# A wait in front of GpSimd's subtraction of layer 2's values, in a four-layer graph attention kernel

## The chip, the core and the metric

The kernel runs on one core of a Trainium2 chip. The metric is the device time of one execution in microseconds; the number given for a kernel is the median of its runs. A core has five engines that work through queues of their own and meet only at semaphores: TensorE (PE, its weight loads PEld), VectorE (DVE), ScalarE (ACT), GpSimd (POOL) and SyncE (SP), which here issues the DMAs.

## The reference, cut to what matters

128 graphs of 128 nodes with 512 features pass through four graph attention layers. Each of the first three has this form (layer 2, the one in which the moved instruction lies, mixes the normalised input itself and has its projection only in the scores):

```
h = max(layernorm(x), 0)
f1, f2 = h @ v1, h @ v2                      # two dots per node
attn = softmax(where(adj, leaky(f1[:, None] + f2[None, :]), -inf))
x = x + elu(attn @ h)                        # layer 2; layers 0 and 1: attn @ (h @ W)
```

Layer 3 is a double layer with four heads and a 1024-wide middle. All data are fp32; the larger products are made in three passes from a "hi" and a "lo" part of each operand (hi·hi, hi·lo, lo·hi), where lo = value - hi.

## The kernel before, in words

A graph fills the 128 partitions, so every tile is 128 rows by 512 features (or 128x128 for scores). The weights stay in SBUF. The work is a software pipeline over graphs: `in_turns` calls, on each engine, a function `turn(g0, ..., g7)`, in which g0 is the graph that enters in this turn and g2 the one that entered two turns ago. A turn holds the pieces of all graphs in flight, in an order that is written out by hand for each engine. An engine works strictly in that order; a semaphore wait holds everything behind it on that engine. `g.count()` is the value that a semaphore has once graph g is done, and `g.count(back=-2)` the value for the graph two behind g, that is g0 when g is g2. There are 128 + 7 turns.

The pieces around the change, all in one turn:

- ScalarE: normalises g0 (L790 writes `h0`), copies g2's normalised tile as its hi part (L793, `val_hi2[:] = h2`), exponentials of g2's scores (L797), Prelu of g1's score row (L801), a mask copy (L809), scales g2's attention by its reciprocal (L813, `attn2_done`), g1's exponentials (L817), Prelu of g0's score row (L821), hi part of g2's transposed attention (L825), g1's attention (L829, `attn1_done`).
- VectorE: the two dots of g0 (L1372 `dots0a`, L1376 `dots0b`, each reads `h0` and a 128x512 tile of broadcast weights, both in SBUF, and writes its sum by an accumulator read), the reciprocal of g2's sums (L1380, `recip2_done`), the masked maximum of g1 (L1385), the output sum of g5 (L1396: a PSUM bank, a column of factors and a tile in SBUF), g1's reciprocal (L1159) and the lo part of g2's attention (L1163).
- TensorE: among the products of layer 3 (L476 to L478, 128x512 each) stand transposes: L547 (g2's score row), L561 (g1's), L571 (g0's, waits for `dots0b_done`), L575 (g2's attention, waits for `attn2_done`), L588 (g1's attention, waits for `attn1_done`), and then g2's mix (L490 to L492), which waits for `att2_lo_done` and `val2_lo_done`. L618 are the four transposes of layer 3's attention, L625 that of layer 4's row.
- GpSimd: small steps of the layer norms; then the lo part of g2's values (L1076: `val_lo2 = h2 - val_hi2`, three SBUF tiles, waits for `val2_hi_done`); then g4's attention times its reciprocals (L1088, waits for `recip3_done`). L1043 spreads layer 3's score rows, L1092 and L1106 add tiles. GpSimd issues no DMA.

The first turns also load the weights and split them into hi and lo.

Of the kernel before, what the change touches and what calls it, by code (L numbers as in the profile page):

```python
# [65 lines left out]
def gat_layers_kernel(nc, x, adj, w0, a0, w1, a1, wfc, afc, w3, as3, ad3, b3, w4, as4, ad4, b4,  # L66
# [9 lines left out]
    with ExitStack() as ctx:  # L76
# [6 lines left out]
        def sem(name):  # L83
            return ctx.enter_context(nc.semaphore(name))
# [144 lines left out]
        dots0b_done = sem("dots0b_done")  # L229
# [740 lines left out]
        def _(pool):  # L970
            def turn(g0, g1, g2, g3, g4, g5, g6, g7):
# [101 lines left out]

                if g2:
                    pool.wait_ge(val2_hi_done, g2.count())
                    pool.tensor_tensor(val_lo2[:], h2[:], val_hi2[:].bitcast(F32), ALU.subtract).then_inc(val2_lo_done, 1)  # L1076

                if g0 and g0.first:
# [38 lines left out]
                if g0 and g0.first:  # L1117
                    pool.wait_ge(pool_setup_done, 5)
                    pool.tensor_tensor(w_lo[1][:, 3, :], att3[:].rearrange("p h n -> p (h n)"), w_hi[1][:, 3, :].bitcast(F32), ALU.subtract).then_inc(pool_setup_done, 1)

            in_turns(B, turn)

        @block.vector
# [307 lines left out]
```

## Time and profile before

| | |
|---|---|
| median of 3 runs | 3303.39 us (3303.27 to 3304.97) |
| profiled execution | 3304.32 us, its span 3302.5 us |
| TensorE busy | 3194.0 us, 97% |
| VectorE busy | 2768.2 us, 84% |
| ScalarE busy | 2512.0 us, 76% |
| GpSimd busy | 1662.8 us, 50% |
| mean granted TensorE clock | 0.988 |

Busy is the time in which an engine has an instruction in work, over the span of the profiled execution; stretches of full-size matmuls are pipelined, so that a new one starts every 0.233 us though each is shown with about 0.4 us.

### The profile page before, as it was taken

The numbers are of one execution on the slowest core, as the hardware profiler recorded it, in microseconds if no ns is written. First come the engines' busy times: TensorE is split into PE (matmuls) and PEld (weight loads), VectorE is DVE, ScalarE is ACT, GpSimd is POOL, SyncE is SP. The second block draws the span as 40 slices with busy tenths as digits, with TensorE's granted clock in tenths as the row PEclk, the third lists the DMA queues.
The fourth block names the chain that finished last, engine by engine and source line by source line (L and its number), as shares of the span: only waits on it lengthen the run. The fifth ranks groups of instructions, "written<-read, shape, count | busy, mean of one in ns | idle before, by whom it ended". The sixth has DMA issues, their size and how long they took to land.

```text
span 3302.5 us, 55578 instructions
## 1 busy us (share of the span) xinstructions
PE 3194.0 (97%) x17312; PEld 2624.6 (79%) x17312; DVE 2768.2 (84%) x8429; ACT 2512.0 (76%) x6552; POOL 1662.8 (50%) x2967
## 2 busy tenths in 40 slices
PE   3899999999999999999999999999999999999997
PEld 2688888888888888888888888888888888888886
DVE  6788888888888888888888888888888888888885
ACT  3677777777777777777777777777777777777774
POOL 5455455455545545545545545554554554554552
PEclk7999999999999999999999999999999999999998
DMA  3000000000000000000000000000000000000000
GB/s 126 26 23 26 23 27 26 23 26 26 23 26 23 26 26 23 26 26 23 26 23 26 26 23 26 25 23 27 23 26 27 23 26 27 22 26 23 26 19 17
DMA packets 60070, 88.90 MB, mean 27 GB/s; under 512 B 6624, under 2 KB 23136, under 8 KB 59776
## 3 DMA queue, kind: packets, MB, share of 16 engines
q1 hardware_dynamic: 59776, 85.35, 8.1%
q8 instruction: 139, 2.28, 0.3%
q14 instruction: 155, 1.27, 0.1%
HBM read 51.77 MB, written 33.55 MB: 26 GB/s over the span
## 4 chain that ended last, share of the span: by engine, by line
PE 80%; DVE 8%; ACT 6%; issue 4%; POOL 1%; DMA 0%; DVEq 0%; SPq 0%; ACTq 0%
PE ps_bank L476 17%; PE ps_bank L478 17%; PE ps_bank L477 17%; PE ps_bank L680 4%; PE ps_bank L601 4%; PE ps_bank L669 3%; PE ps_bank L612 3%; DVE sb_junk_b L1376 3%; ACT sb_h L790 3%; DVE sb_junk_a L1372 3%; PE ps_bank L497 2%; PE ps_bank L491 2%; PE ps_bank L490 2%; PE ps_bank L492 2%; PE ps_bank L660 2%
## 5 line engine op out<-in xcount | busy, mean ns | idle before, releaser
L1076 POOL TENSOR_TENSOR sb_val_lo<-sb_h,sb_val_hi 128x512 fp32r<-128x512 f32 x128 | 164.6, 1286 | 540.9 <-ACT sb_val_hi L793 540.9
L476 PE MATMUL ps_bank<-sb_w_hi,sb_hT_hi 128*128 128x512 f32 x1024 | 421.5, 412 | 0.0
L476 PE MATMUL ps_bank<-sb_w_hi,sb_mix_hi 128*128 128x512 f32 x1024 | 417.1, 407 | 2.0 <-DVE sb_mix_lo L1211 1.5
L478 PE MATMUL ps_bank<-sb_w_hi,sb_mix_lo 128*128 128x512 f32 x1024 | 406.4, 397 | 0.0
L477 PE MATMUL ps_bank<-sb_w_lo,sb_mix_hi 128*128 128x512 f32 x1024 | 404.9, 395 | 0.0
L478 PE MATMUL ps_bank<-sb_w_hi,sb_hT_lo 128*128 128x512 f32 x1024 | 404.9, 395 | 0.0
L477 PE MATMUL ps_bank<-sb_w_lo,sb_hT_hi 128*128 128x512 f32 x1024 | 403.4, 394 | 0.0
L1092 POOL TENSOR_TENSOR sb_h<-sb_x,sb_h 128x512 f32<-128x512 f32 x128 | 164.5, 1285 | 281.0 <-ACT sb_h L853 281.0
L1088 POOL TENSOR_TENSOR sb_sc<-sb_sc,sb_rc 128x512 f32<-128x512 f32 x128 | 133.4, 1042 | 331.1 <-DVE sb_rc L1172 331.1
L897 ACT ACTIVATE sb_h<-ps_bank 128x512 f32<-128x512 f32 x128 | 76.5, 598 | 248.0 <-PE ps_bank L478 248.0
L476 PE MATMUL ps_bank<-sb_w_hi,sb_h_hi_b 128*128 128x512 f32 x512 | 234.8, 459 | 0.0
L478 PEld LDWEIGHTS ps_bank<-sb_w_hi,sb_mix_lo 128*128 128x128 f32 x1024 | 192.5, 188 | 47.6
L478 PEld LDWEIGHTS ps_bank<-sb_w_hi,sb_hT_lo 128*128 128x128 f32 x1024 | 192.4, 188 | 45.5
L476 PEld LDWEIGHTS ps_bank<-sb_w_hi,sb_mix_hi 128*128 128x128 f32 x1024 | 193.0, 189 | 43.1 <-DVE sb_mix_lo L1211 1.8
L477 PEld LDWEIGHTS ps_bank<-sb_w_lo,sb_mix_hi 128*128 128x128 f32 x1024 | 193.0, 189 | 41.2
L1275 DVE SCALAR_TENSOR_TENSOR sb_x<-ps_bank,sb_h 128x512 f32<-128x512 f32 x128 | 88.6, 692 | 160.0 <-POOL sb_h L1006 160.0
L477 PEld LDWEIGHTS ps_bank<-sb_w_lo,sb_hT_hi 128*128 128x128 f32 x1024 | 193.6, 189 | 34.1
L1376 DVE CUSTOM_DVE_ANT_0 sb_junk_b<-sb_h,sb_v_b 128x512 f32<-128x512 f32 x128 | 212.6, 1661 | 4.4
L476 PEld LDWEIGHTS ps_bank<-sb_w_hi,sb_hT_hi 128*128 128x128 f32 x1024 | 193.8, 189 | 28.3
L476 PE MATMUL ps_bank<-sb_w_hi,sb_h_hi_a 128*128 128x512 f32 x512 | 213.6, 417 | 2.3 <-DVE sb_h_lo_a L1336 2.3
L478 PE MATMUL ps_bank<-sb_w_hi,sb_h_lo_a 128*128 128x512 f32 x512 | 203.3, 397 | 0.0
L477 PE MATMUL ps_bank<-sb_w_lo,sb_h_hi_a 128*128 128x512 f32 x512 | 203.1, 397 | 0.0
(246 smaller groups left out, 10698.9 us busy)
## 6 DMA issues: line engine op xcount, KB each, us to landing
sb_x<-in_x SPq DMA_DIRECT2D x128, 256.0 KB, 2.6
out<-sb_x SPq DMA_DIRECT2D x128, 256.0 KB, 2.0
sb_adj_i<-in_adj SPq DMA_DIRECT2D x128, 64.0 KB, 2.0
sb_x<-in_w SPq DMA_DIRECT2D x3, 1024.0 KB, 5.7
sb_sc<-in_w SPq DMA_DIRECT2D x3, 256.0 KB, 6.2
sb_att<-in_w SPq DMA_DIRECT2D x3, 256.0 KB, 6.7
sb_val3a<-in_w SPq DMA_DIRECT2D x3, 256.0 KB, 5.9
sb_val3b<-in_w SPq DMA_DIRECT2D x3, 256.0 KB, 6.1
```

The source lines that it names most:

```text
L476: pe.matmul(dst[:], a, wh[:, k, q * F:(q + 1) * F], start=(k == 0), stop=False)
L477: pe.matmul(dst[:], a, wl[:, k, q * F:(q + 1) * F], start=False, stop=False)
L478: return pe.matmul(dst[:], b, wh[:, k, q * F:(q + 1) * F], start=False, stop=(k == n - 1))
L601: mm = pe.matmul(ps_mixT1[:, c * P:(c + 1) * P], h1[:, c * P:(c + 1) * P], att1[:], start=True, stop=True)
L612: mm = pe.matmul(ps_mixT0[:, c * P:(c + 1) * P], h0[:, c * P:(c + 1) * P], sc0[:], start=True, stop=True)
L669: mm = pe.matmul(ps_mix3b[:, f * P:(f + 1) * P], val3b[:, f * P:(f + 1) * P], att3[:, 2 + f // 2, :], start=True, stop=True)
L680: mm = pe.matmul(ps_mix3a[:, f * P:(f + 1) * P], val3a[:, f * P:(f + 1) * P], att3[:, 0 + f // 2, :], start=True, stop=True)
L790: act.activation(h0[:], x0[:, g0.slot, :], ACT.Relu, scale=rstd0[:, g0.slot, :], bias=nm0[:, g0.slot, :]).then_inc(norm0_done, 1)
L1076: pool.tensor_tensor(val_lo2[:], h2[:], val_hi2[:].bitcast(F32), ALU.subtract).then_inc(val2_lo_done, 1)
L1088: pool.tensor_tensor(sc3[:], sc3[:], rc3[:, g3.slot, :].rearrange("p (h o) -> p h o", o=1).broadcast_to([P, H, P]), ALU.mult).then_inc(att ...
L1092: pool.tensor_tensor(h2[:], x2[:, g2.slot, :], h2[:], ALU.add).then_inc(resid2_done, 1)
L1376: dve.tensor_tensor_reduce(junk_b[:], h0[:], v_b[0][:, 1, :], 1.0, 0.0, ALU.mult, ALU.add, s0[:, g0.slot, 1:2]).then_inc(dots0b_done, 1)
```

## The change

In front of the subtraction L1076 GpSimd waits for one semaphore more: the second layer-0 dot (`dots0b_done`) of the graph that entered two turns later, which is g0 of the same turn. The wait stands only where that graph exists.

```
                 if g2:
                     pool.wait_ge(val2_hi_done, g2.count())
+                    if g2.has_next(2):
+                        pool.wait_ge(dots0b_done, g2.count(back=-2))
                     pool.tensor_tensor(val_lo2[:], h2[:], val_hi2[:].bitcast(F32), ALU.subtract).then_inc(val2_lo_done, 1)
```

## Rows read from the trace of the kernel before

**Rows 1.** The page: the chain that ended last, share of the span by engine.

```profile
PE 80%; DVE 8%; ACT 6%; issue 4%; POOL 1%; DMA 0%; DVEq 0%; SPq 0%; ACTq 0%
```

**Rows 2.** Waits of TensorE's weight loads, 600 to 3000 us: total, times, longest.

```profile
PEld ps_bank L571 <- DVE sb_s L1376: 42.0, 96, 0.4
PEld ps_bank L575 <- ACT sb_sc L813: 36.2, 96, 0.4
PEld ps_bank L547 <- DVE sb_s L1355: 0.8, 3, 0.3
```

**Rows 3.** Chain that ended last, in order of time, one turn: start, length.

```profile
1504.27 0.34 ACT ps_bank L786
...
1507.12 0.60 issue
```

**Rows 4.** TensorE in order of time, same turn: start, length, line.

```profile
1503.96 0.27 PE L547 MATMUL ps_bank<-sb_eye,sb_s 128*128 128x128 f32 x1
...
1506.17 0.27 PE L561 MATMUL ps_bank<-sb_eye,sb_s 128*128 128x128 f32 x1
1506.20 0.48 PE L476 MATMUL ps_bank<-sb_w_hi,sb_h_hi_b 128*128 128x512 f32 x1
...
1507.45 0.40 PE L478 MATMUL ps_bank<-sb_w_hi,sb_h_lo_b 128*128 128x512 f32 x1
1507.85 0.32 PE L571 MATMUL ps_bank<-sb_eye,sb_s 128*128 128x128 f32 x1
1508.36 0.33 PE L575 MATMUL ps_bank<-sb_eye,sb_sc 128*128 128x128 f32 x1 [0.19 <-ACT sb_sc L813]
1508.44 0.48 PE L476 MATMUL ps_bank<-sb_w_hi,sb_h_hi_b 128*128 128x512 f32 x1
...
1513.20 0.60 PE L618 MATMUL ps_bank<-sb_eye,sb_sc 128*128 128x128 f32 x4
1513.64 0.27 PE L625 MATMUL ps_bank<-sb_eye,sb_s 128*128 128x128 f32 x1
```

**Rows 5.** L1376: ns shortest, median, longest; its shortest execution, the one of this turn.

```profile
L1376 DVE CUSTOM_DVE_ANT_0 sb_junk_b<-sb_h,sb_v_b x128: 693/1669/1678, 27.1 to 3200.7; 128x512 f32<-128x512 f32 x128
...
59.95 0.69 DVE L1376 CUSTOM_DVE_ANT_0 sb_junk_b<-sb_h,sb_v_b 128x512 f32<-128x512 f32 x1
...
1506.11 1.67 DVE L1376 CUSTOM_DVE_ANT_0 sb_junk_b<-sb_h,sb_v_b 128x512 f32<-128x512 f32 x1
```

**Rows 6.** GpSimd in order of time, same turn.

```profile
1505.94 1.29 POOL L1076 TENSOR_TENSOR sb_val_lo<-sb_h,sb_val_hi 128x512 fp32r<-128x512 f32 x1 [4.24 <-ACT sb_val_hi L793]
1509.80 1.04 POOL L1088 TENSOR_TENSOR sb_sc<-sb_sc,sb_rc 128x512 f32<-128x512 f32 x1 [2.57 <-DVE sb_rc L1172]
```

**Rows 7.** Other engines in order of time, same turn.

```profile
1507.90 0.40 ACT L813 ACTIVATE sb_sc<-sb_sc,sb_rc 128x128 f32<-128x128 f32 x1 [0.88 <-DVE sb_rc L1380]
...
1507.98 0.74 DVE L1396 SCALAR_TENSOR_TENSOR sb_x<-ps_bank,sb_rc,sb_x 128x512 f32<-128x512 f32 x1
...
1508.59 0.32 ACT L821 ACTIVATE ps_bank<-ps_bank,sb_s 128x128 f32<-128x128 f32 x1
...
1509.00 0.39 ACT L829 ACTIVATE sb_sc<-sb_sc,sb_rc 128x128 f32<-128x128 f32 x1
...
1509.55 0.17 DVE L1172 RECIPROCAL sb_rc<-sb_sm 128x4 f32<-128x4 f32 x1
...
1509.69 0.14 PEld L588 LDWEIGHTS ps_bank<-sb_eye,sb_sc 128*128 128x128 f32 x1
```

**Rows 8.** VectorE instructions that lie inside a long one of GpSimd.

```profile
1523.47 1.30 POOL L1043 TENSOR_TENSOR sb_mov<-sb_rows,sb_pat 128x512 fp32r<-128x512 f32 x1 [0.24 <-DVE sb_rows L1316]
...
1523.63 0.69 DVE L1323 SCALAR_TENSOR_TENSOR ps_bank<-ps_bank,sb_val3a 128x512 f32<-128x512 f32 x1
...
3224.68 1.28 POOL L1076 TENSOR_TENSOR sb_val_lo<-sb_h,sb_val_hi 128x512 fp32r<-128x512 f32 x1 [3.56 <-ACT sb_val_hi L793]
...
3225.28 0.16 DVE L1380 RECIPROCAL sb_rc<-sb_sm 128x1 f32<-128x1 f32 x1 [0.56 <-ACT sb_sc L797]
```

More of the change, by code:

```diff
@@ L1075, in turn @@
                     pool.wait_ge(val2_hi_done, g2.count())
+                    if g2.has_next(2):
+                        pool.wait_ge(dots0b_done, g2.count(back=-2))
                     pool.tensor_tensor(val_lo2[:], h2[:], val_hi2[:].bitcast(F32), ALU.subtract).then_inc(val2_lo_done, 1)
```

## The prediction

> **What bounds the kernel now.** I read the page first: TensorE is busy 97% of the span (the table above), yet the chain that ended last is only 80% TensorE, with 8% VectorE, 6% ScalarE and 4% "issue" [rows 1]. So TensorE almost fills the time, and somewhere it waits. The view of waits of its weight loads, over 96 turns of the steady part (600 to 3000 us), says where: before L571 (transpose of the layer-0 scores, waits for VectorE's second layer-0 dot, L1376) 0.44 us a turn, before L575 (transpose of layer 2's attention, waits for ScalarE L813) 0.38 us a turn, and before L547 almost never [rows 2]. Nothing else stalls the weight loads. Both stalls hang on one instruction: the second layer-0 dot "dots0b" (L1376), then the reciprocal L1380, then ScalarE L813, then L575. The chain in order of time leaves TensorE at L547, goes through ScalarE (L786) and the two dots to L575, and holds in the midst of L1376 a stretch of 0.60 us called "issue" that belongs to no work [rows 3].
>
> How much of the turn is lost there is read from TensorE's own order of time [rows 4]. Four transposes take from 1513.20 to 1513.64, 0.11 us each. L547 (one transpose) and nine full matmuls take from 1503.96 to 1506.17, so a full matmul every (2.21 - 0.11)/9 = 0.233 us. The last matmul ahead of L571 starts at 1507.45, so L571 could start at 1507.68; it starts at 1507.85. L575 could start 0.11 later, at 1507.79, and the matmul behind it another 0.03 later (as 1506.20 follows 1506.17), at 1507.82; it starts at 1508.44. TensorE loses 0.62 us in this turn.
>
> **Why dots0b is long.** Of its 128 executions the median is 1669 ns and the shortest 693 ns [rows 5]. The short one, at 59.95, is in the second turn, where no graph has reached layer 2 and L1076 doesn't exist; GpSimd does nothing then. In the steady turn GpSimd's subtraction (L1076, 128x512, three SBUF tiles) begins at 1505.94 and lasts 1.29 us to 1507.23 [rows 6]; dots0b begins at 1506.11, 0.17 us behind it, and ends at 1507.78 [rows 5]: 0.98 us more than 0.69. I take it that dots0b, which reads two SBUF tiles, is held by the subtraction: its own 0.69 us would then have begun at 1507.09, 1.15 us after the subtraction's start.
>
> The Trainium skill, "SBUF — State Buffer", section "Who interferes with whom", says that a VectorE instruction with two SBUF inputs contends with a GpSimd instruction that reads SBUF, and that the later of two in contention blocks until the first ends. By that rule alone dots0b would end at 1507.23 + 0.69 = 1507.92; the trace has 1507.78, so it agrees in kind and misses by 0.14 us.
>
> **The change part by part.** One semaphore wait is added ahead of L1076, in each turn with both g2 and g0: graphs 0 to 125, 126 turns. Nothing is removed, and no DMA lies behind it (GpSimd issues none).
>
> *The subtraction moves.* dots0b would run 1506.11 to 1506.80. GpSimd answers VectorE 0.08 us later (the reciprocal L1172 ends at 1509.72 [rows 7], L1088 starts at 1509.80), so the subtraction runs from 1506.89 to 1508.18, 0.95 us later than now. Who waits for it: TensorE's layer-2 mix (L490 to L492), right behind L588, not before 1509.69 now (L588's weight load [rows 7]) and 1509.07 when TensorE runs 0.62 us earlier: 0.9 us to spare. Behind it on GpSimd stands L1088, which now begins at 1509.80 after 2.57 us of idle time [rows 6] and would be wanted at 1509.2: 1.0 us to spare. After L1088 GpSimd waits for ScalarE again. So the later subtraction costs nothing. The wait instruction itself falls into GpSimd's idle time before the subtraction, 4.24 us.
>
> *dots0b gets shorter.* So does the end of the reciprocal L1380, for which L813 waits: 0.98 us earlier. L813 starts at 1507.90 after 0.88 us of idle time [rows 7], so ScalarE is free at 1507.02, and L813 runs from there to 1507.42; L575 wants it at 1507.79, 0.37 us of slack. Both TensorE stalls go, and the gain is what TensorE lost, 0.62 us, not the 0.98 us that dots0b gives back. The rest becomes slack.
>
> *What is late next.* L588, the transpose of layer 1's attention, loads at 1509.69 now and would at 1509.07. It needs L829 [rows 7]. From L813 to L829 ScalarE takes 1.10 us now, so L829 could start at 1508.12; but L821, in between, waits for L571 and a latency of 0.31 us (L547 at 1503.96 [rows 4] to L786 at 1504.27 [rows 3]): not before 1507.99. From L821 to L829 it is 0.41 us, so L829 runs from 1508.40 to 1508.79, and L588 has 0.28 us of slack, about as much as now (1509.39 against 1509.69). From there all engines follow TensorE: ScalarE's copy behind L588 waits for it, VectorE's next subtraction for ScalarE, and layer 2's normalisation of the next graph for TensorE's layer-1 products. So I see the whole turn move by 0.62 us and no second stall.
>
> *VectorE behind the subtraction.* It now overlaps other instructions: L1385 (PSUM and one SBUF tile), L1396 (PSUM, one SBUF tile, and a column of factors in SBUF) and L1159. Nearest rows [rows 8]: L1323, PSUM and one SBUF tile, runs 0.69 us from 1523.63, inside GpSimd's L1043 of 1523.47 to 1524.77, and isn't longer for it; the reciprocal L1380 at 3225.28 takes 0.16 us inside the subtraction of 3224.68 to 3225.96. Free, then. Only L1396 has no such row: it takes 0.74 us [rows 7] and doesn't meet a long GpSimd instruction. Its cost lies between nothing (L1323) and a full hold as of dots0b (the first rival). I take nothing: it is L1323 with a column in place of a constant.
>
> The same section of the Trainium skill says that a VectorE instruction with at most one SBUF input does not contend with GpSimd; it doesn't say whether a column of factors counts. "VectorE: DVE Perf Modes", section "Two Vector instructions with no wait between them", counts such a pointer scalar among the SBUF inputs where the compiler compares them. If it counts here too, the time is that of the first rival.
>
> **The sum.** 126 turns x 0.62 = 78 us. The first few, while weights still load, have other waits and may give back less, so I take 77. The profiled execution is 3304.3 us (its span 3302.5), 0.9 over the median of the runs; 3304.3 - 77 = 3227.3, and against the median 3303.4 - 77 = 3226.4. Forecast 3226.
>
> **The rivals.**
> 1. *L1396 is held by the moved subtraction.* Its work would begin 1.15 us after 1506.89, at 1508.04, and end at 1508.78; reciprocal L1159 (as L1380, 0.16 us) out at 1508.94, then L829, 0.39 us and the latencies (some 0.1 us), so L588 would load at 1509.41 and not 1509.07. Of 0.62 us, 0.28 are left: 35 us, 3268. For it: no row shows L1396 under GpSimd. Against it: L1323.
> 2. *dots0b is slow for another reason* (its own operands), and the overlap is a coincidence. Then the subtraction begins at 1507.86, ends at 1509.15, just before L1088 is wanted, and nothing moves: 3303. Against it: 693 ns with GpSimd idle, same instruction.
> 3. *Slower: the small instructions behind dots0b are held*, the reciprocal L1380 first. It would be out at 1508.04 + 0.16 = 1508.20 against 1507.86 now (L813 starts at 1507.90 [rows 7]), and L575 would be as much later: 0.34 us a turn, 43 us, 3346. It decides as soon as L1380 ends after 1507.86. Against it: L1380's row under the subtraction at 3225.28, and it is issued before the subtraction can start.
> 4. *The added wait never holds*: dots0b would have to be done when the subtraction wants to start. It is 1.84 us behind (1505.94 to 1507.78). No chance of its own.
>
> **How the numbers follow.** Forecast (0.55 to 0.66 us a turn) 0.87; rival 1, whole or in part, 0.07; rival 2, 0.03; rival 3, 0.03. Faster 0.94, same 0.03, slower 0.03 (within 0.2%, 7 us, is what a measurement of this kernel can't tell from no change). Bounds: if all idle time of the weight loads came back, 0.44 + 0.38 = 0.82 us, it were 103 us, 3200; the start-to-start reading above excludes that much. 0.55 to 0.66 us is 69 to 83 us, 3220 to 3234. I widen the upper end into rival 1's partial case, to 3242, and the lower by 1.
>
> **What the profile after would show.** L1376 at 0.69 us in nearly every turn; L1076 starting some 0.1 us behind it; no wait of L571 or L575 on the weight loads; turns 0.62 us shorter than the mean of (3200.7 - 27.1)/127 = 25.0 us between L1376's first and last start [rows 5]; TensorE at 99% in the steady part; VectorE's busy time less by 126 x 0.98 = 123 us; L1396 still at 0.74 us. Wrong if L1396 or L1385 is longer than now (rival 1 or 3), if L1376 keeps 1.67 us (rival 2), or if a new wait, at L588 or L547, appears.

## The result and the profile after

The kernel after takes 3224.6 us (median of 4 runs, 3222.9 to 3225.0), the one before 3303.8 us (4 runs): ratio 0.9759, 95% interval 0.9742 to 0.9776, 79 us less. The forecast was 3226. The profiled execution has a span of 3221.1 us; lines behind the change are numbered two higher (L1376 is now L1378, L1076 is L1078). The page of the kernel after:

```profile
span 3221.1 us, 55704 instructions
...
PE 3134.9 (97%) x17312; PEld 2626.2 (82%) x17312; DVE 2647.4 (82%) x8429; ACT 2526.8 (78%) x6552; POOL 1659.0 (52%) x2967
...
PE 96%; DVE 2%; ACT 1%; POOL 0%; DMA 0%; issue 0%; SPq 0%; DVEq 0%; ACTq 0%
...
L1078 POOL TENSOR_TENSOR sb_val_lo<-sb_h,sb_val_hi 128x512 fp32r<-128x512 f32 x128 | 165.1, 1290 | 669.5 <-DVE sb_s L1378 661.5
```

The chain that ended last was 80% TensorE [rows 1]; now it is 96%, and "issue", ScalarE and VectorE have all but left it. The subtraction waits for L1378 and not for ScalarE. VectorE is busy for 2647.4 us, 120.8 less than before; the forecast was 123. Some of it went back to the masked maximum L1385 (now L1387), which takes 292 ns in the steady part where it took 266. The waits of TensorE's weight loads in the same stretch as in [rows 2] are one line now. Behind it stands one stretch of the view of windows: start and end, length, then for PE, PEld, DVE, ACT and POOL the busy time with the number of instructions, then the granted clock, the DMA share and GB/s.

```profile
PEld ps_bank L547 <- DVE sb_s L1357: 0.8, 3, 0.3
```

```profile
600.00:1100.00 500.00, 500.00 (x2791) 420.32 (x2790) 417.81 (x1331) 402.74 (x1045) 263.02 (x476) 1.00 0.08 25
```

Both lines of L571 and L575, 42.0 and 36.2 us, are gone, and nothing has come in their place; L547 stands as it did. TensorE is busy 500.00 of 500 us: the steady turn is now TensorE's own work. Next come the second dot over all 128 executions (shortest, median and longest in ns, to be held against [rows 5]) and one turn of all engines in order of time (against [rows 4], [rows 6] and [rows 7]):

```profile
L1378 DVE CUSTOM_DVE_ANT_0 sb_junk_b<-sb_h,sb_v_b x128: 691/692/1624, 27.3 to 3122.1; 128x512 f32<-128x512 f32 x128
```

```profile
1518.63 0.69 DVE L1378 CUSTOM_DVE_ANT_0 sb_junk_b<-sb_h,sb_v_b 128x512 f32<-128x512 f32 x1
...
1519.25 0.08 DVE L1378 DVE_READ_ACCUMULATOR2_ANT sb_s<- 128x1 f32 x1
1519.25 0.16 DVE L1382 RECIPROCAL sb_rc<-sb_sm 128x1 f32<-128x1 f32 x1
...
1519.44 0.40 ACT L813 ACTIVATE sb_sc<-sb_sc,sb_rc 128x128 f32<-128x128 f32 x1
1519.48 1.28 POOL L1078 TENSOR_TENSOR sb_val_lo<-sb_h,sb_val_hi 128x512 fp32r<-128x512 f32 x1 [5.25 <-DVE sb_s L1378]
1519.52 0.29 DVE L1387 CUSTOM_DVE_ANT_0 sb_sc<-ps_bank,sb_m_nat 128x128 f32<-128x128 f32 x1
...
1519.74 0.75 DVE L1398 SCALAR_TENSOR_TENSOR sb_x<-ps_bank,sb_rc,sb_x 128x512 f32<-128x512 f32 x1
...
1520.21 0.27 PE L571 MATMUL ps_bank<-sb_eye,sb_s 128*128 128x128 f32 x1
...
1520.32 0.27 PE L575 MATMUL ps_bank<-sb_eye,sb_sc 128*128 128x128 f32 x1
1520.32 0.19 PEld L476 LDWEIGHTS ps_bank<-sb_w_hi,sb_h_hi_b 128*128 128x128 f32 x1
...
1520.94 0.40 ACT L829 ACTIVATE sb_sc<-sb_sc,sb_rc 128x128 f32<-128x128 f32 x1
```

dots0b takes 0.69 us. The subtraction follows its accumulator read (ended at 1519.33) by 0.15 us. ScalarE's L813 comes 0.03 us behind the reciprocal, L571 and L575 stand 0.11 us apart, as two transposes do that wait for nothing. L1398, the one instruction for which there was no row, lies wholly inside the subtraction (1519.48 to 1520.76) and takes 0.75 us.

The longest execution of dots0b, 1624 ns, is that of graph 0. There it meets another subtraction of GpSimd, which splits weights and reads other tiles:

```profile
26.79 1.59 POOL L1121 TENSOR_TENSOR sb_w_lo<-sb_att,sb_w_hi 128x512 fp32r<-128x512 f32 x1
...
27.30 1.62 DVE L1378 CUSTOM_DVE_ANT_0 sb_junk_b<-sb_h,sb_v_b 128x512 f32<-128x512 f32 x1
```

So the hold doesn't hang on the tiles of layer 2.

The turn's length shows the gain without its ends. It is taken from the starts of the DMA that fetches the mask, between graphs 10 and 120, divided by 110:

| kernel | turn, us | against after |
|---|---|---|
| before | 24.919 | +0.630 |
| after | 24.290 | |
| wait in every second turn | 24.604 | +0.314 |
| wait for dots0a | 24.294 | +0.004 |
| memsets for the subtraction, no wait | 24.307 | +0.017 |
| dots0b with one input, no wait | 24.295 | +0.005 |
| dots0b halved | 24.293 | +0.003 |
| further dot, 128 columns | 24.257 | -0.033 |
| further dot, 512 columns | 24.508 | +0.218 |
| further dot, 128 columns, scratch tile last | 24.295 | +0.005 |
| after, unused tile | 24.256 | -0.034 |
| before, unused tile | 24.880 | +0.590 |
| wait for layer 1's reciprocal | 24.595 | +0.305 |
| wait for layer 0's maximum | 25.581 | +1.291 |

126 turns at 0.630 us are 79.3 us, and the medians of the runs differ by 79.2. The spans of the two profiled executions differ by 81.4. The further 2.1 us are not a gain of the change: from the last of these DMAs to the end it is 123.7 us in the profile before and 121.1 after, but also 121.7 in the kernel before with an unused tile (no wait) and 123.2 in the kernel that waits for dots0a. The end of the run varies by some 2 us with the wait and without it.

### The profile page after: what moved, and what is told of

Its sections match the earlier page's. It is cut to its first block, busy times and chain, and to the rows that moved or that the text cites. A ratio compares the mean times of both kernels' runs of the same rounds, so it can differ in the third digit from the quotient of the medians.

```text
span 3221.1 us, 55704 instructions
## 1 busy us (share of the span) xinstructions
PE 3134.9 (97%) x17312; PEld 2626.2 (82%) x17312; DVE 2647.4 (82%) x8429; ACT 2526.8 (78%) x6552; POOL 1659.0 (52%) x2967
## 3 DMA queue, kind: packets, MB, share of 16 engines
q14 instruction: 156, 1.28, 0.1%
## 4 chain that ended last, share of the span: by engine, by line
PE 96%; DVE 2%; ACT 1%; POOL 0%; DMA 0%; issue 0%; SPq 0%; DVEq 0%; ACTq 0%
PE ps_bank L476 22%; PE ps_bank L478 22%; PE ps_bank L477 22%; PE ps_bank L601 4%; PE ps_bank L669 4%; PE ps_bank L680 4%; PE ps_bank L612 4%; PE ps_bank L497 2%; PE ps_bank L490 2%; PE ps_bank L491 2%; PE ps_bank L492 2%; PE ps_bank L660 2%; PE ps_bank L618 2%; PE ps_bank L703 1%; DVE sb_h L1144 1%; DVE sb_h L1133 1%
## 5 line engine op out<-in xcount | busy, mean ns | idle before, releaser
L1078 POOL TENSOR_TENSOR sb_val_lo<-sb_h,sb_val_hi 128x512 fp32r<-128x512 f32 x128 | 165.1, 1290 | 669.5 <-DVE sb_s L1378 661.5
L478 PE MATMUL ps_bank<-sb_w_hi,sb_h_lo_b 128*128 128x512 f32 x512 | 202.1, 395 | 0.0
L477 PE MATMUL ps_bank<-sb_w_lo,sb_h_hi_b 128*128 128x512 f32 x512 | 202.0, 395 | 0.0
```

What stands on the lines that cost most here:

```text
L477: pe.matmul(dst[:], a, wl[:, k, q * F:(q + 1) * F], start=False, stop=False)
L478: return pe.matmul(dst[:], b, wh[:, k, q * F:(q + 1) * F], start=False, stop=(k == n - 1))
```

## The experiments

### What holds the dot

Four kernels ask whether dots0b is held by the subtraction, by which property of the two, and who of them wins.

**The wait is for the first dot.**

```
-                        pool.wait_ge(dots0b_done, g2.count(back=-2))
+                        pool.wait_ge(dots0a_done, g2.count(back=-2))
```

> The wait is for the first of the two layer-0 dots instead of the second, so the subtraction is let go when dots0b is just about to start: some 0.1 us behind dots0b's start, where it was 0.17 us ahead of it in the kernel before. Theory A, whichever of the two starts first keeps the shared read path: dots0b stays at 0.69 us, the subtraction is held instead (its shown length grows from 1.29 us towards 1.8 us), time 3224 to 3230. Theory B, any overlap holds the dot whichever comes first: dots0b at 1.4 to 1.7 us, time 3280 to 3305.

Measured: 3224.7 us, ratio to the kernel before 0.9758 (0.9744 to 0.9773). In order of time:

```profile
1519.19 0.69 DVE L1378 CUSTOM_DVE_ANT_0 sb_junk_b<-sb_h,sb_v_b 128x512 f32<-128x512 f32 x1
...
1519.30 1.73 POOL L1078 TENSOR_TENSOR sb_val_lo<-sb_h,sb_val_hi 128x512 fp32r<-128x512 f32 x1 [4.54 <-DVE sb_s L1374]
```

The two still overlap, but now the dot is 0.11 us ahead, and it is the subtraction that grows, from 1.29 to 1.73 us. Theory A holds: the one that starts first runs at its own speed and the other pays. The 0.44 us cost nothing (a turn of 24.294 us against 24.290), because GpSimd has slack there. The reciprocal L1382 now runs inside the subtraction too (from 1519.80) and keeps its median of 158 ns. A wait that merely swaps the order of two starts is worth as much as one that takes them apart.

**GpSimd writes only.**

```
+        junk_p = sb("junk_p", [P, F])          # behind junk_b
...
-                    pool.tensor_tensor(val_lo2[:], h2[:], val_hi2[:].bitcast(F32), ALU.subtract).then_inc(val2_lo_done, 1)
+                    pool.memset(junk_p[:], 0.0)
+                    pool.memset(val_lo2[:].bitcast(F32), 0.0).then_inc(val2_lo_done, 1)
```

> The kernel before, without the wait, with the subtraction replaced by two memsets of 128x512 tiles that start where the subtraction started (so layer 2's lo part of the values is zero: that part of the computation is left out). GpSimd is then busy and writes SBUF while dots0b runs, but reads nothing. Theory A, the dot is held by GpSimd's reads: dots0b 0.69 us, time 3224. Theory B, it is held by anything that GpSimd does: dots0b as much longer as the memsets overlap it, 0.3 us or more, and a time between 3240 and 3303.

Measured: 3226.1 us, ratio 0.9763 (0.9747 to 0.9779), without the wait:

```profile
1519.45 0.53 POOL L1077 MEMSET sb_junk_p<- 128x512 f32 x1 [4.24 <-ACT sb_val_hi L794]
...
1519.64 0.69 DVE L1378 CUSTOM_DVE_ANT_0 sb_junk_b<-sb_h,sb_v_b 128x512 f32<-128x512 f32 x1
...
1519.91 0.52 POOL L1078 MEMSET sb_val_lo<- 128x512 f32 x1
```

GpSimd starts at its old place, 0.19 us ahead of the dot, and is busy to 1520.43; the dot takes 0.69 us. It isn't GpSimd's being busy that holds the dot, nor these writes.

**The dot has one input.**

```
-                    dve.tensor_tensor_reduce(junk_b[:], h0[:], v_b[0][:, 1, :], 1.0, 0.0, ALU.mult, ALU.add, s0[:, g0.slot, 1:2]).then_inc(dots0b_done, 1)
+                    if g0.first:
+                        dve.memset(s0[:, :, 1:2], 0.0)
+                    dve.bn_stats(junk_b[:, 0:6], h0[:]).then_inc(dots0b_done, 1)
```

> The kernel before, without the wait, with dots0b replaced by the statistics instruction over the same 128x512 tile h0: one SBUF input in place of two, about the same 0.69 us (the second dot's result is a constant zero: that part of the computation is left out). The subtraction overlaps it as before. Theory A, two SBUF inputs are what is held: 0.69 us under the subtraction, time 3224. Theory B, any VectorE read of SBUF at this place is held: 1.6 us, 3303.

Measured: 3224.2 us, ratio 0.9756 (0.9742 to 0.9771), without the wait:

```profile
1517.73 1.30 POOL L1076 TENSOR_TENSOR sb_val_lo<-sb_h,sb_val_hi 128x512 fp32r<-128x512 f32 x1 [4.25 <-ACT sb_val_hi L793]
...
1517.90 0.70 DVE L1378 BATCH_NORM_STATS2 sb_junk_b<-sb_h 128x6 f32<-128x512 f32 x1
```

The original subtraction starts 0.17 us ahead, exactly as in the kernel before, and an instruction of the same tile size with a single SBUF input runs through in 0.70 us. Together: two SBUF inputs on VectorE's side and reads on GpSimd's side are both needed. The Trainium skill, "SBUF — State Buffer", section "Who interferes with whom", states this: a VectorE instruction with two SBUF inputs contends with a GpSimd instruction that reads SBUF, one with at most one such input, outside the two-port modes, doesn't, and a GpSimd instruction that only writes is no partner; who blocks is decided by the order of issue. The traces agree in all of it (1.67, 0.70 and 0.69 us for VectorE's instruction; 1.73 us for the subtraction when the dot is ahead). Only the full block, until the first of the two has ended, is short in both orders, and by the same 0.14 us. In the kernel before, the dot ended as if its 0.69 us had begun 0.14 us ahead of the subtraction's shown end. In the kernel that waits for dots0a the subtraction lost 0.44 us, where a hold to the dot's shown end (1519.30 to 1519.88) makes 0.58. A hold that ends some 0.14 us before the shown end would give both; no run parts this from a hold that isn't complete.

**Every second turn.**

```
-                    if g2.has_next(2):
+                    if g2.has_next(2) and g2.index % 2 == 0:
```

> The added wait in every second turn only, 63 in place of 126. Theory A, each turn gives back what TensorE lost in it, independent of its neighbours: half the gain, 39 us, time 3264; dots0b alternates between 0.69 and 1.67 us. Theory B, a held dot in one turn takes slack from the next, or the turns share slack: more or less than half, 3240 or 3290.

Measured: 3262.8 us, ratio 0.9874 (0.986 to 0.9889); the turn is 24.604 us, and the mean of before and after is (24.919 + 24.290)/2 = 24.605. In 98 turns of the steady part L571 still waited in 49. The turns are independent.

### Where the rest of the 0.98 us went

The dot gave back 0.98 us and the turn 0.63. Three kernels push on the chain behind the dot from both sides.

**dots0b halved**, on the kernel after: all three operands cut to `[:, 0:F // 2]`.

> The kernel after, with dots0b over 256 columns in place of 512 (half of that dot is left out), so some 0.25 us shorter again in each turn. Theory A, with the wait the two stalls of TensorE are gone and the rest of what dots0b gives back is slack: no further gain, 3222 to 3227. Theory B, the chain through dots0b still sets the turn: 126 x 0.25 = 31 us less, 3193.

Measured: 3224.6 us, ratio 0.9762 (0.9748 to 0.9777); the dot's median is 426 ns. Another 0.27 us a turn bought nothing: the turn is 24.293 us, against 24.290 in the kernel after.

**A further dot** between dots0a and dots0b, over 128 and over 512 columns (k = P or F), on the kernel after:

```
+        junk_c = sb("junk_c", [P, F])          # behind junk_b
+        scrap = sb("scrap", [P, 1])
...
+                    dve.tensor_tensor_reduce(junk_c[:, 0:k], h0[:, 0:k], v_b[0][:, 1, 0:k], 1.0, 0.0, ALU.mult, ALU.add, scrap[:])
                     dve.tensor_tensor_reduce(junk_b[:], h0[:], v_b[0][:, 1, :], ...).then_inc(dots0b_done, 1)
```

> The kernel after, with one more VectorE instruction (a dot over 128 columns into a scratch column, some 0.3 us) between dots0a and dots0b. Theory A, my 0.37 us of slack at the layer-2 attention transpose: 0.3 us is covered, 3224 to 3230. Theory B, the chain has no slack: 0.3 us a turn, 3262.

> The kernel after, with a whole further dot of 128x512 (some 0.73 us) between dots0a and dots0b. Theory A: 0.73 less the slack of 0.37 gives 0.36 us a turn over 128 turns, 46 us, 3270; the stalls before the two transposes come back. Theory B, no slack: 0.73 us a turn, 93 us, 3317. Theory C, twice the slack that I read: 3224 to 3230.

Measured: 3219.6 us (ratio 0.9747, 0.9732 to 0.9761) with 128 columns, and 3252.2 us (0.9848, 0.9833 to 0.9863) with 512. With 128 columns the distance from the first dot's start to dots0b's grows by 0.22 us (0.95 against 0.73), not by the 0.3 that I had expected, and neither transpose waits. The waits of the weight loads with 512 columns, and its dots in order of time (L577 is the former L575):

```profile
PEld ps_bank L577 <- ACT sb_sc L815: 37.0, 98, 0.4
PEld ps_bank L549 <- DVE sb_s L1359: 0.9, 4, 0.3
PEld ps_bank L705 <- issue: 0.5, 2, 0.3
```

```profile
1508.22 0.69 DVE L1376 CUSTOM_DVE_ANT_0 sb_junk_a<-sb_h,sb_v_b 128x512 f32<-128x512 f32 x1 [0.21 <-ACT sb_h L792]
...
1508.96 0.69 DVE L1380 CUSTOM_DVE_ANT_0 sb_junk_c<-sb_h,sb_v_b 128x512 f32<-128x512 f32 x1
...
1509.57 0.68 DVE L1381 CUSTOM_DVE_ANT_0 sb_junk_b<-sb_h,sb_v_b 128x512 f32<-128x512 f32 x1
```

From the first dot's start to dots0b's it is 1.35 us, 0.73 in the kernel after, so the further dot delays dots0b by 0.62 us and not by 0.73. It lengthened the turn by 24.508 - 24.257 = 0.251 us (against the kernel with 128 columns, whose tiles lie alike). 0.62 - 0.25 = 0.37 us of slack, the number of the prediction. My forecast of 3270 is 18 us too high: 14 for the delay that I took too long (0.11 us in each turn), the rest for the place of the tiles (below); the slack was right. And the stall comes back at the attention transpose alone: L571 doesn't wait any more.

### How late the subtraction may be

**Layer 1's reciprocal**, and **layer 0's maximum**, in place of dots0b:

```
-                        pool.wait_ge(dots0b_done, g2.count(back=-2))
+                        pool.wait_ge(recip1_done, g2.count(back=-1))      # one kernel
+                        pool.wait_ge(max0_done, g2.count(back=-2))        # the other
```

> The added wait is for layer 1's reciprocal of the graph one behind (L1161 of the kernel after, out at 1520.55) in place of dots0b (out at 1519.33): the subtraction runs 1.2 us later, from about 1520.70 to 1521.98, and the layer-2 mix wants it at about 1521.8. Theory: the 0.9 us of slack that I read for the subtraction, from row to row, is all used up: 0.1 to 0.3 us a turn lost against the kernel after, 3237 to 3262. Rival, the mix has more slack than I read: 3224.

> The added wait is for the masked maximum of layer 0 (L1170 of the kernel after, ends about 1521.57 where the layer-2 mix starts at 1521.85) in place of dots0b. The subtraction then runs from about 1521.7 to 1523.0, beside VectorE's two layer-4 dots, which read one PSUM and one SBUF tile and should keep 0.66 and 0.69 us. The mix waits for it: 1.1 to 1.2 us a turn, 126 turns, 140 to 150 us over the kernel after, 3365 to 3375, slower than before. If the late subtraction were hidden anyway (rival), 3224 to 3240.

Measured: 3264.2 us (ratio 0.9873, 0.9859 to 0.9886) and 3388.5 us (1.0257, 1.024 to 1.0274). The wait of the mix's first weight load with the reciprocal, then a turn with the maximum:

```profile
PEld ps_bank L490 <- issue: 39.2, 98, 0.7
```

```profile
1498.63 0.08 DVE L1170 DVE_READ_ACCUMULATOR2_ANT sb_mn<- 128x1 f32 x1
...
1498.72 0.66 DVE L1182 CUSTOM_DVE_ANT_0 sb_val3a<-ps_bank,sb_a_b 128x512 f32<-128x512 f32 x1
...
1498.86 1.28 POOL L1078 TENSOR_TENSOR sb_val_lo<-sb_h,sb_val_hi 128x512 fp32r<-128x512 f32 x1 [7.46 <-DVE sb_mn L1170]
...
1499.42 0.69 DVE L1186 CUSTOM_DVE_ANT_0 sb_val3b<-ps_bank,sb_a_b 128x512 f32<-128x512 f32 x1
...
1500.25 0.19 PEld L490 LDWEIGHTS ps_bank<-sb_val_hi,sb_att_hi 128*128 128x128 f32 x1 [1.38 <-issue]
1500.28 0.47 PE L490 MATMUL ps_bank<-sb_val_hi,sb_att_hi 128*128 128x512 f32 x1 [1.04 <-POOL sb_val_lo L1078]
```

With the reciprocal the subtraction is 1.2 us later and 0.305 us a turn are lost: 1.2 - 0.3 = 0.9 us of slack, as predicted. With the maximum the mix (L490) waits 1.38 us in this turn, and the kernel is 85 us slower than the one before (3303.5 in these runs), though dots0b takes its 0.69 us. The turn grows by 1.291 us. I had given 1.1 to 1.2, counting from the subtraction's end to the place of the mix's first matmul (1523.0 against 1521.85); I left out what lies between the two when the mix waits, 0.14 us here (1500.14 to 1500.28). The last lines also show L1182 and L1186, the same operation as the dots but with one PSUM and one SBUF input. They keep 0.66 and 0.69 us: L1182 began 0.14 us ahead of the subtraction, which isn't held by it either (1.28 us), and L1186 lies inside it. This is the closest control for the number of SBUF inputs.

### Where the tiles lie

The kernel with the further dot of 128 columns was 5 us faster than the kernel after, which no theory had. It differs from it by the instruction and by a tile that moves all later tiles. Three kernels part the two: the unused tile alone on the kernels after and before (the two allocations above, nothing else), and the further dot with its scratch tile allocated last.

> The kernel after, with an unused SBUF tile of 2052 bytes a partition allocated behind junk_b, so that all later tiles lie 2052 bytes higher; no instruction is added. The kernel with a further dot of 128 columns was 5 us faster than the kernel after (turn 24.257 us against 24.290), and it had this tile too. Theory A, where the tiles lie makes the 0.03 us a turn: 3219 to 3221. Theory B, the further VectorE instruction does it: 3224 to 3225.

> The kernel before with the same unused tile. Theory A, where the tiles lie: about 4 us less than the kernel before, 3299 to 3300. Theory B: the same as the kernel before, 3303.

> The kernel with the further dot of 128 columns again, but its scratch tile is allocated behind all others, so that the other tiles lie where they lie in the kernel after. Theory A, where the tiles lie: 3224 to 3225. Theory B, the further instruction: 3219 to 3221.

Measured against a kernel before of 3305.5 us in these runs: 3219.0 us (0.9738, 0.9725 to 0.9751), 3298.7 us (0.998, 0.9971 to 0.9988) and 3225.0 us (0.9757, 0.9744 to 0.9771). The turns agree: -0.034, -0.040 and +0.005 us, where the turns of the kernels without this tile that hold no stall and keep the subtraction differ by 0.006 us at most. So it is where the tiles lie, theory A in all three (the second a little below its range). The groups of TensorE's matmuls for 600 to 3000 us show where a part of it sits: those that load from the layer-4 tile `h4_hi_a`, in the kernel after and then in the one with the unused tile.

```profile
L476 PE MATMUL ps_bank<-sb_w_hi,sb_h_hi_a 128*128 128x512 f32 x396 | 164.8, 416 | 0.0
L477 PE MATMUL ps_bank<-sb_w_lo,sb_h_hi_a 128*128 128x512 f32 x396 | 156.6, 395 | 0.0
L478 PE MATMUL ps_bank<-sb_w_hi,sb_h_lo_a 128*128 128x512 f32 x396 | 156.4, 395 | 0.0
```

```profile
L478 PE MATMUL ps_bank<-sb_w_hi,sb_h_hi_a 128*128 128x512 f32 x396 | 163.2, 412 | 0.0
...
L479 PE MATMUL ps_bank<-sb_w_lo,sb_h_hi_a 128*128 128x512 f32 x396 | 155.5, 393 | 0.0
L480 PE MATMUL ps_bank<-sb_w_hi,sb_h_lo_a 128*128 128x512 f32 x396 | 155.2, 392 | 0.0
```

The three groups of that tile take 3.9 us less in 99 turns, of which the other groups give a part back; 99 turns at 0.034 us are 3.4 us. Shown lengths of matmuls overlap, so the distance from each start to the next start counts more. In the same stretch it is 254.7, 233.5 and 232.6 ns in the mean for the three groups of the kernel after, and 250.0, 230.4 and 230.3 with the unused tile: with four of each a turn, 0.040 us. The two kernels without the wait differ by as much (254.5, 233.9 and 233.5 against 251.2, 230.4 and 230.7). The 2052 bytes are one tile of 2048 and one of 4. The 2048 alone don't do it: the kernel with the memsets carries a further tile of this size at the same place, and there the three are 254.9, 233.2 and 233.4 ns, as in the kernel after (its turn of 24.307 us is 0.017 longer, for a reason that wasn't looked for). Whether the 4 bytes alone would do it was not run, and why the address matters to a matmul is open. The kernel after with the unused tile has the lowest median of all, 3219.0 us.

## Why the prediction was right

- **TensorE's loss, 0.62 us a turn, as the cap of the gain.** Measured 0.630. The sum, 77 us, was 79.2.
- **dots0b 0.98 us shorter.** 1669 to 692 ns in the median.
- **Cause: it is held by the subtraction.** Shown by three kernels from three sides: order of start, GpSimd without reads, an instruction with one SBUF input in the dot's place. Rival 2 is out, since without its partner the same dot is fast at the same place.
- **Only 0.62 of the 0.98 us arrives.** Shown: shortening the chain by 0.27 us more gives nothing, lengthening it by 0.22 us costs nothing (0.005 us a turn), and by 0.62 us it costs 0.25.
- **The later subtraction costs nothing, 0.9 us to spare.** Shown: 1.2 us more cost 0.3 a turn.
- **GpSimd's answer after 0.08 us.** It was 0.15 us here. That took 0.07 of the 0.9 us and changed nothing.
- **ScalarE free for L813 at 1507.02.** In the turn shown after, L813 starts at 1519.44 while the copy in front of it (L809, 1519.26, 0.27 us) is shown to 1519.53; so an instruction may start 0.09 us before the one ahead is shown to end. The 0.37 us of slack held all the same, because a second reading was off the other way. I counted from L813's end straight to L575's place (1507.42 to 1507.79). In the kernel before, L813 ended at 1508.30 and the matmul behind L575 started at 1508.44, 0.14 us later; its place without a stall was 1507.82, so my own rows gave 0.40 - 0.14 = 0.26. The two together make 0.35. That the number was met so closely is in part luck.
- **L1396 isn't held.** It met the subtraction in each turn and took 747 ns in the mean, 741 before, and it takes 747 as well where the subtraction comes after it (the kernel that waits for layer 0's maximum). Rival 1 is out, and a column of factors in SBUF doesn't count as a second input here. The prediction took from the Trainium skill, "VectorE: DVE Perf Modes", section "Two Vector instructions with no wait between them", only the compiler's comparison. The same section, where it names what goes through the read interface shared with GpSimd, counts SBUF tensor inputs alone; the trace agrees with that.
- **Rival 3.** The reciprocal takes 159 ns in the mean (153 before) and ends before the subtraction starts; inside the subtraction, in the kernel that waits for dots0a, it takes 158. Rival 3 is out.
- **A sign of being wrong that came, for another cause.** The prediction named a longer L1385 as a sign of rival 1 or 3, and L1385 did go from 266 to 292 ns. It isn't a hold: it is 292 ns too in the kernel that waits for layer 0's maximum, where the subtraction starts 3.1 us behind dots0b and doesn't meet it. It now starts on an idle VectorE, 0.18 us behind the shown end of ScalarE's L801, for which it waits; in the kernel before it followed the reciprocal without a gap. It cost nothing.
- **What is late next: nothing.** No wait at L588; TensorE is busy 100% of the steady part, where I had written 99%.
- **The mis-sized terms** are small: 126 turns gave 79.3 us where 126 x 0.62 gave 78, and the 1 us that I took off for the first turns wasn't lost (the medians differ by 79.2). The forecast of 3226 was 1.4 us too high.

## What to carry to other kernels

When an instruction of VectorE has a median far above its shortest time, look at what GpSimd runs beside it: if the slow one reads two SBUF tiles and GpSimd reads SBUF too, the later starter pays, and the question is only which of the two can afford it. A wait on the engine with slack, even one that reverses two starts by 0.1 us, is then a gain. Its worth is not what the held instruction gives back but what the bounding engine had lost, read start to start. The room for the wait ends before the consumer's place: here the held engine's result was wanted 0.14 us before TensorE's next matmul, both at the attention transpose and at the mix.

Differences of 0.15% between two kernels may come from where the tiles lie alone. Whoever adds a tile for a test should run the tile without the test.

## What the hardware showed that I had not expected

- Unused tiles of 2048 and 4 bytes a partition in front of other tiles made the kernel after 5 to 6 us faster and the kernel before 7 us faster, 0.034 and 0.040 us a turn. Most of it sits in the matmuls that load from one layer-4 tile. A tile of 2048 bytes alone left them as they were; the cause was narrowed no further.
- The later of the two loses 0.14 us less than the overlap of the shown times, whichever engine it is: 0.98 us where the subtraction had 1.12 to run, 0.44 us where the dot had 0.58.
- The masked maximum L1385 (128x128) takes 292 ns on an idle VectorE and 266 ns right behind the reciprocal.
